# The end of a two-layer transformer kernel: identity products moved into TensorE's waits, tanh signalled in halves, the last scaling on three engines

## The chip, the cores and the metric

The kernel runs on one core of one Trainium2 chip. The metric is the time of one execution in microseconds of device time; lower is better. The time before is a median of three runs.

## The reference, cut to what matters

Two post-norm layers act on a sequence x of 16 batches of 256 tokens with 128 features. Layer 0 is a windowed attention and a mixture of 16 experts of which four are used for each token; layer 1 is an attention with 16 heads of 8 and, in place of a feed-forward, a recurrence over the batches. The change touches only the last steps of layer 1:

```
def step(c, xt):                       # one step for each of the 16 batches
    ft = sigmoid(xt @ wf.T + c @ uf.T + bf)
    it = sigmoid(xt @ wi.T + c @ ui.T + bi)
    gt = tanh(xt @ wc.T + c @ uc.T + bc)
    return ft * c + it * gt, None
c_final, _ = lax.scan(step, c0, x)
h = tanh(einsum('tbi,oi->tbo', x, wo) + c_final @ uo.T + bo)
x = layernorm(x + h)                   # over the 128 features, no scale or shift
```

Everything that can be worked out batch by batch (x @ wo.T + bo) is ready before the recurrence ends. Only c_final @ uo.T, the same for every batch, has to wait for it, and tanh, the sum and the normalisation of all 4096 tokens stand behind it.

## The kernel before, in words

Tokens lie on the 128 partitions, so a batch is two tiles of 128 tokens by 128 features. Each engine has its own instruction stream and waits on counted semaphores. The attention of layer 1 is one software pipeline over batches: `attention_loop` calls `attention(b, par)` for b from -1 to 17, and each call has eight steps p = 0 to 7. In call b the scores and exponentials belong to batch b (with maxima for b + 1 and projections for b + 2), the norm and the transposes of the normalised rows x3 to batch b - 1, and the gates of the recurrence to batch b - 2. The calls b = 16 (written B in the code) and b = 17 therefore have little left to do: the end of batch 15's attention and the last two steps of the recurrence.

In call 16 TensorE's order is: the values product at p = 0 (line 947), transposes of its result at p = 1 (967), transposes of the attention output `otok` at p = 2 (980), the output projection at p = 3 (991), the gates of batch 14 at p = 4 and p = 6 (1034, 1035, 1038), and the transposes of x3 at p = 7 (1006). VectorE normalises batch 15 between p = 3 and p = 7 (1540 to 1563), with GpSimd raising the variance to the power -0.5 (612). In call 17 `last_gates` makes the gates of batch 15: first the products with x3T (1047, 1049), then, when the state is there, those with c2 (1053). VectorE forms the final state c2 (1609 to 1612).

The output of the recurrence before its tanh, x @ wo.T + bo, is kept in `xo_all` in SBUF. To add c_final @ uo.T to it in PSUM, TensorE multiplies `xo_all` by the identity into the eight PSUM banks: `outputs_in(c)` does that for a group c of four batches (banks 2c and 2c + 1, called halves), with two products of 512 columns, each of which appears as two passes in the trace. These are the identity products, line 1071. `state_in(c)` then adds the product of the final state on top (line 1078) and signals `h_full` once for the group. Before the change `outputs_in(0)` and `outputs_in(1)` stand at p = 5 of call 16, `outputs_in(2)` in the middle of `last_gates`, and `outputs_in(3)` between the state products of groups 1 and 2.

After that four groups of eight tiles go through this chain: ScalarE takes tanh of both banks of a group in one instruction (line 1270); VectorE adds it to x (1634, `squared`), takes mean and variance of the eight tiles (84, 91, 93, 94); GpSimd raises to the power -0.5 (732); VectorE refines the result and makes the shift (105 to 109, 1641, `scales`); ScalarE scales each tile (1275); SyncE stores it (486). VectorE does the sum and statistics of group c + 1 before the refinement of group c. In the last group ScalarE scales four tiles and VectorE four (1645), and each part has a store of its own.

Of the kernel before, what the change touches and what calls it, by code (L numbers as in the profile page):

```python
# [9 lines left out]
ACT = mybir.ActivationFunctionType  # L10
ALU = mybir.AluOpType

B, N, D = 16, 256, 128
# [99 lines left out]
def build(nc, t, out):  # L113
    ctx = ExitStack()
    with ctx:
# [175 lines left out]
        def rows_of(b):  # L291
# [13 lines left out]
            b2_mm xg_in0 xg_in1 xg_in2 xg_in3 tin_mm xgT_ready wA_ready wB_ready up_mm hid_ready dn_mm yrow_ready ys_out0 ys_out1  # L305
            cw_in lora_mm c_set cleared mrow_in to_full to_free st_full exps1 s_full max_done pv_full o_free full0 full1 free0 free1 a1_ready parts_ready
            qkd_out stk zeros_out nm_ready x2_ready x2_kept x3_ready x3_kept gate_act scan_done
            yk_in0 yk_in1 gates_in weighed comb_done var2_ready pow2_ready posc_ready xo_kept h_full fin_dve var3_ready pow3_ready scale_ready h_act fin_ready out_done""".split()
        s = {n: sem(n) for n in names}


# [62 lines left out]
        def _(sp):  # L374
# [115 lines left out]
                sp.wait_ge(s["fin_ready"], c + 1)  # L490
                store(8 * c, 8)
            sp.wait_ge(s["fin_ready"], GROUPS)
            store(8 * GROUPS - 8, 4)
            sp.wait_ge(s["fin_dve"], 1)
            store(8 * GROUPS - 4, 4)
            sp.wait_ge(s["out_done"], 16 * (GROUPS + 1))

        @block.gpsimd
        def _(pool):
# [230 lines left out]
            for c in range(GROUPS):  # L730
                pool.wait_ge(s["var3_ready"], c + 1)
                g.tensor_tensor(rstd2[:, c, :], ve2[:, c, :], minus_half[:, :], ALU.pow).then_inc(s["pow3_ready"], 1)

        @block.tensor
        def _(pe):
# [189 lines left out]
            def attention(b, par, steps=range(8)):  # L925
                nxt = (par + 1) % 3
                for p in steps:
# [11 lines left out]
                    if p % 2 == 0 and has(b, off):  # L939
                        need(pe, "exps1", 8 * b + p)  # L940
                        need(pe, "o_free", 4 * b + (p // 2 - 1))
                        need(pe, "to_free", 4 * b + (p // 2 - 1))
                        vpar = par if off == 0 else (par + 2) % 3
                        for jt in range(TT):
                            for r in range(4):
                                hd = 4 * j + r
                                last = mm(OB[32 * r:32 * r + 32, 0:N], v32[:, vpar, jt, hd, :], pc[:, hd // 2 % 4, r % 2, jt, :],  # L947
                                          start=(jt == 0), stop=(jt == TT - 1))
                        last.then_inc(s["pv_full"], 1)
                    if p == 4 and has(b, -2):  # L950
                        if isinstance(b, int) and b == B + 1:
                            last_gates(b)
                        else:
                            need(pe, "scan_done", b - 1)
                            need_x2T_x3T(pe, b)
                            gates(b, GA)
                    if p == 5 and isinstance(b, int) and b == B:
                        outputs_in(0)
                        outputs_in(1)
                    if p == 6 and has(b, -2) and not (isinstance(b, int) and b == B + 1):  # L960
                        gates(b, GB)
                    if p == 5 and has(b, 1):
# [1 line left out]
                    if p % 2 == 1 and has(b, off):  # L964
                        need(pe, "o_free", 4 * b + (p - 1) // 2)
                        for it in range(TT):
                            last = nc.tensor.transpose(TO[:, it * 128:(it + 1) * 128], oTc[:, it * 128:(it + 1) * 128], ident[:, :])
                        last.then_inc(s["to_full"], 1)
                    if p == 1 and has(b, 0):
                        maxima_T(b, TMB, 1, 2 * b + 2)  # L970
                    if p == 1 and has(b, 2):
# [4 lines left out]
                    if p == 2 and has(b, -1):  # L976
                        need_free(pe, b, TOT)
                        need(pe, "to_free", 4 * b)
                        for it in range(TT):
                            last = nc.tensor.transpose(shared(TOT)[:, it * 128:(it + 1) * 128], otok[:, it, :], ident[:, :])  # L980
                        last.then_inc(s[f"full{TOT[0]}"], 1)
                    if p == 3 and has(b, 1):
                        need_free(pe, b, VP)
                        for jt in range(TT):
                            last = mm(shared(VP)[:, jt * D:(jt + 1) * D], x2T[:, nxt, jt * 128:(jt + 1) * 128], cw[:, 2, :], start=True, stop=True)
                        last.then_inc(s[f"full{VP[0]}"], 1)
# [7 lines left out]
                    if p == 7 and (has(b, 3) or has(b, -1)):  # L994

                        need_free(pe, b, TX)
                        if isinstance(b, int) and b == -2:
                            need(pe, f"free{QK[0]}", tally[QK[0]].before(b, QK[1] + 1))
                        if has(b, 3):
                            need(pe, "x2_ready", b + 4)  # L1000
                            for it in range(TT):
                                last = nc.tensor.transpose(shared(TX, b)[:, it * 128:(it + 1) * 128], x2c[:, it, :], ident[:, :])
                        if has(b, -1):
                            need(pe, "x3_ready", b)
                            for it in range(TT):
                                last = nc.tensor.transpose(shared(TX, b)[:, N + it * 128:N + (it + 1) * 128], x3c[:, it, :], ident[:, :])
                        last.then_inc(s[f"full{TX[0]}"], 1)

            def scores(b, p, nxt):

# [30 lines left out]
            def last_gates(b):  # L1041

                need_x2T_x3T(pe, b)
                parts = (GA, 0, 0), (GA, 1, 1), (GB, 0, 2)
                for use, n, k in parts:
                    need_free(pe, b, use)
                    mm(shared(use)[:, n * N:(n + 1) * N], gw[:, k, :], x3T[:, :], start=(n == 0), stop=False)
                for it in range(TT):
                    mm(shared(GB)[:, N + it * D:N + (it + 1) * D], x3T[:, it * 128:(it + 1) * 128], gw[:, 3, :], start=False, stop=False)
                outputs_in(2)  # L1050
                need(pe, "scan_done", b - 1)
                for use, n, k in parts:
                    last = mm(shared(use)[:, n * N:(n + 1) * N], gu[:, k, :], c2[:, :], start=False, stop=(n == 1 or use == GB))
                    if n == 1 or use == GB:
                        last.then_inc(s[f"full{use[0]}"], 1)

            def outputs_in(c):

                need(pe, "xo_kept", 4 * (c + 1))
                if c == 0:  # L1060
                    need(pe, "exps1", 8 * B)
                if c in (1, 2):
                    need(pe, "max_done", H1 * B)
                if c == 2:
                    need(pe, "o_free", 4 * B)
                    need(pe, "to_free", 4 * B)
                if c == 3:
                    for k in range(2):
                        need(pe, f"free{k}", tally[k].before(B + 2))
                for half in range(2):  # L1070
                    mm(bank[2 * c + half][:, :], ident[:, :], xo_all[:, 8 * c + 4 * half:8 * c + 4 * half + 4, :].rearrange("q t d -> q (t d)"), start=True, stop=False)

            def state_in(c):

                wo3 = gu[:, 3, :].rearrange("q (o d) -> q o d", o=1).to_broadcast([128, 2, D])
                for half in range(2):
                    for it in range(TT):
                        last = mm(bank[2 * c + half].rearrange("q (k i d) -> q k i d", k=2, i=TT)[:, :, it, :], c2[:, it * 128:(it + 1) * 128], wo3, start=False, stop=(it == TT - 1))
                last.then_inc(s["h_full"], 1)

            for n in range(NT + 2):
                tile(n)
# [9 lines left out]
            pe.wait_ge(s["scan_done"], B + 1)  # L1092
            state_in(0)
            state_in(1)
            outputs_in(3)
            state_in(2)
            state_in(3)

# [1 line left out]
        def _(act):  # L1100
# [165 lines left out]
                    weigh_ahead(-2, n - 119)  # L1266
            attention_loop(act, attention)
            for c in range(GROUPS):
                act.wait_ge(s["h_full"], c + 1)
                sc.activation(xo_all[:, 8 * c:8 * c + 8, :].rearrange("q t d -> q (t d)"), psum[:, 1024 * c:1024 * c + 1024], ACT.Tanh).then_inc(s["h_act"], 1)  # L1270
            for c in range(GROUPS):
                act.wait_ge(s["scale_ready"], c + 1)
                for k in range(8 if c < GROUPS - 1 else 4):
                    x = x_all[:, 8 * c + k, :]
                    last = sc.activation(x, x, ACT.Identity, scale=rstd2[:, c, k:k + 1], bias=shift2[:, c, k:k + 1])
                last.then_inc(s["fin_ready"], 1)
# [2 lines left out]
        def _(dve):  # L1279
# [350 lines left out]
            def squared(c):  # L1630

                x, h = x_all[:, 8 * c:8 * c + 8, :], xo_all[:, 8 * c:8 * c + 8, :]
                dve.wait_ge(s["h_act"], c + 1)
                v.tensor_tensor(x, x, h, ALU.add)
                v.drain()
                moments(v, x, 8, st2, mv2[:, c], nh2[:, c, :], ve2[:, c, :]).then_inc(s["var3_ready"], 1)

            def scales(c):
# [1 line left out]
                refine(v, rstd2[:, c, :], nh2[:, c, :], u2[:, :])  # L1640
                v.scalar_tensor_tensor(shift2[:, c, :], mv2[:, c, :, 0], -1.0, rstd2[:, c, :], ALU.mult, ALU.mult).then_inc(s["scale_ready"], 1)
                if c == GROUPS - 1:
                    for k in range(4, 8):
                        x = x_all[:, 8 * c + k, :]
                        last = v.tensor_scalar(x, x, mv2[:, c, k, 0:1], rstd2[:, c, k:k + 1], ALU.subtract, ALU.mult)
                    last.then_inc(s["fin_dve"], 1)
# [63 lines left out]
```

## Time and profile before

| what | value |
|---|---|
| median of 3 runs | 1423.19 us (1420.87 to 1427.43) |
| span of the profiled execution | 1445.1 us; no other time of that execution is recorded |
| TensorE busy in the span | 1272.4 us (88%), VectorE 1014.5, ScalarE 931.4, GpSimd 770.7 |
| mean granted TensorE clock | 0.960 of 2.4 GHz |
| from the start of call 16 (line 947 at 1393.37) to the end | 51.7 us |
| from the first state product (line 1078 at 1415.20) to the end | 29.9 us |

Times in the profile count from the first instruction of the execution. Engines are PE (TensorE matmul), PEld (its weight loads), DVE (VectorE), ACT (ScalarE), POOL (GpSimd) and SP (SyncE). The end of a matmul in the trace is modelled and holds its latency, so that one matmul may begin before the one ahead of it has ended.

### The profile page before, as it was taken

What the parts mean: (1) busy time and instruction counts of PE and PEld (TensorE: products, weight loads), DVE (VectorE), ACT (ScalarE), POOL (GpSimd) and SP (SyncE); (2) the same over time, 40 slices, a digit from 0 to 9 for tenths busy, and PEclk for the clock granted to TensorE, in tenths of its full rate; (3) what the DMA queues carried; (4) which work ended last, traced back from release to release, by engine and by line L of the source; (5) the groups of instructions that cost most, each with busy time, mean ns of one, the idle gap of its engine ahead of it and who ended that gap; (6) DMA issues with size and microseconds to landing.
All of it is one profiled execution on the core that took longest, in us unless ns stands there. A gap on an engine that the chain in (4) does not pass through costs nothing.

```text
span 1445.1 us, 36685 instructions
## 1 busy us (share of the span) xinstructions
PE 1272.4 (88%) x9756; PEld 971.6 (67%) x9756; DVE 1014.5 (70%) x3763; ACT 931.4 (64%) x2825; POOL 770.7 (53%) x981
## 2 busy tenths in 40 slices
PE   7999999999999999984899998996787788788973
PEld 3777776777777777764899998993455455455652
DVE  2677777777777777775677776766787677678835
ACT  5878777777777778772465665653565555556644
POOL 1557777777777777775222121235466666664132
PEclk9999999999999999997899999997899989999997
DMA  9612222221112222221222223222323223222102
GB/s 340 206 60 74 73 73 73 73 73 54 47 51 72 69 71 71 73 74 58 62 71 82 77 82 90 81 79 65 80 58 78 67 53 85 58 61 64 36 1 59
DMA packets 149016, 110.98 MB, mean 77 GB/s; under 512 B 12833, under 2 KB 137249, under 8 KB 148770
## 3 DMA queue, kind: packets, MB, share of 16 engines
q1 hardware_dynamic: 139842, 92.45, 22.0%
q0 software_dynamic: 8192, 16.79, 4.1%
q8 instruction: 46, 0.75, 0.2%
q14 instruction: 72, 0.59, 0.1%
q10 hardware_dynamic: 864, 0.39, 0.1%
HBM read 47.27 MB, written 61.93 MB: 76 GB/s over the span
## 4 chain that ended last, share of the span: by engine, by line
PE 60%; DVE 10%; issue 8%; ACT 7%; another core or an unknown queue 4%; DMA 3%; SPq 3%; DVEq 3%; ACTq 1%; POOL 0%; POOLq 0%
PE psum L911 9%; PE psum L922 8%; PE psum L798 6%; PE psum L835 6%; PE psum L853 5%; PE psum L746 4%; PE psum L815 3%; PE psum L753 3%; PE psum L947 3%; PE psum L747 3%; ACT wall L1183 2%; PE psum L935 2%; PE psum L1018 2%; ACT P L1153 2%
## 5 line engine op out<-in xcount | busy, mean ns | idle before, releaser
L554 POOL TENSOR_SCALAR P<-P,rinv 128x192 f32<-128x192 f32 (+1 forms) x384 | 308.5, 816 | 158.7 <-DVE rinv L1335 151.7
L1153 ACT ACTIVATE P<-shifted,least 128x192 f32<-128x192 f32 (+1 forms) x512 | 240.2, 470 | 100.6 <-DVE least L1321 99.1
L1175 ACT ACTIVATE hid<-psum,wA 128x128 f32<-128x128 f32 x576 | 164.4, 368 | 123.8 <-PE psum L911 120.2
L1512 DVE TENSOR_REDUCE mx<-psum 128x2 f32<-128x512 f32 x256 | 165.2, 687 | 66.4 <-PE psum L1018 42.3
L1321 DVE CUSTOM_DVE_ANT_0 shifted<-psum,band 128x192 f32<-128x192 f32 (+1 forms) x512 | 168.9, 385 | 27.5 <-PE psum L798 27.2
L598 POOL DMA_INDIRECT yk<-xs,posc x128 | 125.6, 981 | 107.4 <-DVE wA L1473 57.6
L1183 ACT ACTIVATE wall<-psum 128x1024 f32<-128x1024 f32 x128 | 130.8, 1022 | 65.7 <-PE psum L935 47.5
L911 PE MATMUL psum<-xgT,wA 128*128 128x128 f32 x1152 | 156.0, 279 | 2.0 <-ACT hid L1175 1.4
L922 PE MATMUL psum<-wB,hid 128*128 128x128 f32 x1152 | 152.6, 276 | 0.0
L911 PEld LDWEIGHTS psum<-xgT,wA 128*128 128x128 f32 x1152 | 143.3, 195 | 3.2 <-ACT hid L1175 1.8
L835 PEld LDWEIGHTS psum<-ident,P 128*128 128x128 f32 x1024 | 117.6, 141 | 35.8 <-issue 29.4
L544 POOL DMA_INDIRECT xs<-x1c,pos x120 | 120.3, 1002 | 39.1 <-issue 35.1
L922 PEld LDWEIGHTS psum<-wB,hid 128*128 128x128 f32 x1152 | 140.6, 193 | 0.0
L835 PE MATMUL psum<-ident,P 128*128 128x128 f32 x1024 | 134.9, 275 | 3.6 <-POOL P L554 1.5
L798 PE MATMUL psum<-kT,qT 64*128 64x192 f32 (+1 forms) x1024 | 131.5, 375 | 0.6 <-DVE least L1321 0.6
L853 PE MATMUL psum<-PT,V 128*64 128x256 f32 (+1 forms) x1024 | 111.0, 359 | 0.7 <-DVE PT L1309 0.7
L798 PEld LDWEIGHTS psum<-kT,qT 64*128 64x128 f32 x1024 | 80.2, 186 | 38.6 <-issue 36.9
L1153 ACT ACTIVATION_READ_ACCUMULATOR P<-shifted,least 128x1 f32 x512 | 95.9, 187 | 0.0
L1473 DVE COPY wA<-wall 128x516 f32 x144 | 63.0, 437 | 41.5 <-ACT hid L1175 28.0
L1309 DVE COPY PT<-psum 128x448 f32<-128x448 f32 x128 | 79.1, 618 | 16.9 <-PE psum L853 7.3
L746 PE MATMUL psum<-hT,wg 128*128 (+1 forms) x256 | 88.9, 429 | 1.4 <-ACT kT L1110 0.9
L1476 DVE COPY wB<-wall 128x640 f32 x144 | 74.2, 515 | 20.9 <-DVE yrow L1502 1.5
(261 smaller groups left out, 2537.0 us busy)
## 6 DMA issues: line engine op xcount, KB each, us to landing
xs<-zrow SPq DMA_DIRECT2D x34, 1024.0 KB
xg<-xs SPq DMA_DIRECT2D x144, 64.0 KB, 1.8
xs<-yrow SPq DMA_DIRECT2D x144, 64.0 KB
wall<-in_wall SPq DMA_DIRECT2D x1, 8232.0 KB, 36.3
qkd<-parts SPq DMA_DIRECT2D x64, 96.0 KB
kst<-qkd SPq DMA_DIRECT2D x22, 128.0 KB
qst<-qkd SPq DMA_DIRECT2D x22, 128.0 KB
wall<-qkd SPq DMA_DIRECT2D x20, 128.0 KB
```

Source lines behind the costliest of these rows:

```text
L554: g.tensor_scalar(x, x, rinv[:, par, n:n + 1], None, ALU.mult).then_inc(s["pn_ready"], 1)
L746: mm(J[:, 0:N], wg[:, r * 128:(r + 1) * 128], tok, start=True, stop=True)
L798: last = mm(bk[:, c0:c0 + w], qT[64 * h:64 * h + 64, p, it * 128:(it + 1) * 128], kT[64 * h:64 * h + 64, p, 0:w], start=True, stop=True)
L835: last = nc.tensor.transpose(bk[:, c0:c0 + 128], P[:, par1, it, h, jt * 128:(jt + 1) * 128], ident[:, :])
L853: last = mm(OTB[64 * h:64 * h + 64, k * N + c0:k * N + N], V[:, jt, r * 128 + 64 * h:r * 128 + 64 * h + 64], PT[:, k, h, keys], start=(jt ...
L911: mm(up(n, f), wA[:, n % 4, f * 128:(f + 1) * 128], xgT[:, n % 4, :], start=True, stop=True).then_inc(s["up_mm"], 1)
L922: last = mm(DN[n % 2][:, 0:D], hid[:, m, f, :], wB[:, m, f * D:(f + 1) * D], start=(f == 0), stop=(f == FC - 1))
L1153: last = sc.activation(P[:, par, it, h, 0:w], shifted[:, par, it, h, 0:w], ACT.Exp, scale=-1.0, bias=least[:, par, n:n + 1], accum_out=row ...
L1175: sc.activation(hid[:, n % 4, f, :], up(n, f), ACT.Gelu, bias=wA[:, n % 4, F + f:F + f + 1]).then_inc(s["hid_ready"], 1)
L1183: sc.activation(pc[:, p % 4, :, :, :].rearrange("q h j n -> q (h j n)"), ST, ACT.Exp, scale=SCALE1).then_inc(s["exps1"], 1)
L1321: v.tensor_tensor_reduce(out=shifted[:, par, it, h, 0:w], in0=bk[:, c0:c0 + w], in1=band[:, it, 0:w], scale=-SCALE0, scalar=3.0e38, op0=AL ...
L1512: v.tensor_reduce(out=mx[:, :, h], in_=SB[(par + 1 + h) % 3].rearrange("q (i n) -> q i n", i=TT), axis=mybir.AxisListType.X, op=ALU.max).t ...
```

## The change

The call `outputs_in(c)` becomes `outputs_in(c, half)`, one product of 512 columns. The four products of groups 0 and 1 leave p = 5 of call 16 and stand, one each, behind the steps of p = 0, 1, 2 and 7 of the same call; the two of group 2 leave the middle of `last_gates` and stand behind its last product. `state_in` signals each half. ScalarE takes tanh bank by bank and signals each, and VectorE adds in two halves, each behind its own signal. In the last group ScalarE scales tiles 0 and 1, VectorE 2 to 5, GpSimd 6 and 7; the two stores are of six and of two tiles, the second behind a new semaphore `fin_pool`.

```
@@ sync
             sp.wait_ge(s["fin_ready"], GROUPS)
-            store(8 * GROUPS - 8, 4)
             sp.wait_ge(s["fin_dve"], 1)
-            store(8 * GROUPS - 4, 4)
+            store(8 * GROUPS - 8, 6)
+            sp.wait_ge(s["fin_pool"], 1)
+            store(8 * GROUPS - 2, 2)
@@ gpsimd, at its end
+            pool.wait_ge(s["scale_ready"], GROUPS)
+            for k in range(6, 8):
+                x = x_all[:, 8 * GROUPS - 8 + k, :]
+                last = g.tensor_scalar(x, x, mv2[:, GROUPS - 1, k, 0:1], rstd2[:, GROUPS - 1, k:k + 1], ALU.subtract, ALU.mult)
+            last.then_inc(s["fin_pool"], 1)
@@ tensor, attention
                         last.then_inc(s["pv_full"], 1)
+                        if isinstance(b, int) and b == B and p == 0:
+                            outputs_in(0, 0)
...
-                    if p == 5 and isinstance(b, int) and b == B:
-                        outputs_in(0)
-                        outputs_in(1)
...
                         last.then_inc(s["to_full"], 1)
+                        if isinstance(b, int) and b == B and p == 1:
+                            outputs_in(0, 1)
...
                         last.then_inc(s[f"full{TOT[0]}"], 1)
+                        if isinstance(b, int) and b == B:
+                            outputs_in(1, 0)
...
                         last.then_inc(s[f"full{TX[0]}"], 1)
+                        if isinstance(b, int) and b == B:
+                            outputs_in(1, 1)
@@ tensor, last_gates
-                outputs_in(2)
                 need(pe, "scan_done", b - 1)
...
+                for half in range(2):
+                    outputs_in(2, half)
@@ tensor, state_in
-                last.then_inc(s["h_full"], 1)
+                    last.then_inc(s["h_full"], 1)
@@ scalar
-                act.wait_ge(s["h_full"], c + 1)
-                sc.activation(xo_all[:, 8 * c:8 * c + 8, :].rearrange("q t d -> q (t d)"), psum[:, 1024 * c:1024 * c + 1024], ACT.Tanh).then_inc(s["h_act"], 1)
+                for half in range(2):
+                    act.wait_ge(s["h_full"], 2 * c + half + 1)
+                    first = 8 * c + 4 * half
+                    sc.activation(xo_all[:, first:first + 4, :].rearrange("q t d -> q (t d)"), bank[2 * c + half], ACT.Tanh).then_inc(s["h_act"], 1)
...
-                for k in range(8 if c < GROUPS - 1 else 4):
+                for k in range(8 if c < GROUPS - 1 else 2):
@@ vector, squared
-                dve.wait_ge(s["h_act"], c + 1)
-                v.tensor_tensor(x, x, h, ALU.add)
+                for half in range(2):
+                    dve.wait_ge(s["h_act"], 2 * c + half + 1)
+                    v.tensor_tensor(x[:, 4 * half:4 * half + 4, :], x[:, 4 * half:4 * half + 4, :], h[:, 4 * half:4 * half + 4, :], ALU.add)
@@ vector, scales
-                    for k in range(4, 8):
+                    for k in range(2, 6):
```

## Rows read from the trace of the kernel before

**Rows 1.** The page's first line.

```profile
span 1445.1 us, 36685 instructions
```

**Rows 2.** Timeline, call 16: start, length, engine, line, count, idle before and releaser.

```profile
1393.37 1.07 PE L947 MATMUL psum<-wall,v 128*32 128x256 f32 x16 [0.47 <-ACT wall L1183]
1394.95 0.44 PE L967 MATMUL psum<-ident,oTc 128*128 128x128 f32 x2 [0.50 <-ACT oTc L1187]
...
1396.17 0.41 PE L980 MATMUL psum<-ident,otok 128*128 128x128 f32 x2 [0.79 <-DVEq L1596]
...
1397.14 1.20 PE L991 MATMUL psum<-cw,oT 128*128 128x128 f32 x4 [0.57 <-ACT oT L1190]
...
1398.38 0.42 DVE L1540 TENSOR_TENSOR sums<-psum,x_all 128x256 f32<-128x256 f32 x1 [2.38 <-PE psum L991]
...
1401.98 0.60 DVE L1563 TENSOR_SCALAR x3c<-sums,mv,rstd 128x128 f32<-128x128 f32 x2
...
1406.75 0.44 PE L1006 MATMUL psum<-ident,x3c 128*128 128x128 f32 x2 [0.84 <-ACT wall L1209]
...
1407.66 1.56 PE L1047 MATMUL psum<-x3T,gw 128*128 128x256 f32 x6 [0.47 <-ACT x3T L1220]
```

**Rows 3.** Chain that ended last, from the gates to the last gates: start, length, what.

```profile
1401.17 3.43 PE psum L1071 x8
1404.60 0.43 PE psum L1034 x2
...
1405.47 0.46 PE psum L1038 x4
...
1409.67 1.72 PE psum L1071 x4
...
1412.29 0.47 ACT tf L1204
```

**Rows 4.** Stretches of 1 us: busy time by engine, then PEclk (granted clock), DMA.

```profile
1396.00:1397.00 1.00, 0.41 (x2) 0.20 (x2) 0.00 (x0) 0.38 (x1) 0.66 (x1) 1.00 0.00 0
1397.00:1398.00 1.00, 0.86 (x4) 0.89 (x5) 0.00 (x0) 0.00 (x0) 0.00 (x0) 0.52 0.00 0
...
1401.00:1402.00 1.00, 1.00 (x4) 0.51 (x3) 0.50 (x4) 0.79 (x2) 0.24 (x1) 1.00 0.03 8
```

**Rows 5.** Timeline, from the final state to the first sum.

```profile
1415.20 3.72 PE L1078 MATMUL psum<-gu,c 128*128 128x256 f32 x16 [2.52 <-DVE c L1612]
1417.23 1.02 ACT L1270 ACTIVATE wall<-psum 128x1024 f32<-128x1024 f32 x1 [3.47 <-PE psum L1078]
1418.36 1.23 DVE L1634 TENSOR_TENSOR x_all<-x_all,wall 128x1024 f32<-128x1024 f32 x1 [3.21 <-ACT wall L1270]
```

**Rows 6.** Timeline, earlier calls: the projection of line 991, and instructions over 512 columns.

```profile
1339.43 0.60 ACT L1201 ACTIVATE parts<-psum 128x512 bf16<-128x512 f32 x1 [0.97 <-PE psum L975]
...
1340.09 0.68 DVE L1573 TENSOR_TENSOR rest<-psum,parts 128x512 f32<-128x512 f32 x1
...
1381.99 0.66 PE L991 MATMUL psum<-cw,oT 128*128 128x128 f32 x4
```

**Rows 7.** A stretch of 10 us in the groups' chain, columns as in rows 4.

```profile
1420.00:1430.00 10.00, 4.09 (x18) 3.04 (x16) 9.26 (x50) 5.00 (x10) 4.19 (x2) 0.89 0.00 1
```

**Rows 8.** Timeline, the last scalings on ScalarE and VectorE.

```profile
1436.42 4.72 ACT L1275 ACTIVATE x_all<-x_all,shift,rstd 128x128 f32<-128x128 f32 x12 [1.50 <-DVE shift L1641]
...
1438.15 1.11 DVE L1645 TENSOR_SCALAR x_all<-x_all,mv,rstd 128x128 f32<-128x128 f32 x4
```

**Rows 9.** Stretches of 0.5 us at the end; the last two columns are DMA share and GB/s.

```profile
1440.00:1440.50 0.50, 0.00 (x0) 0.00 (x0) 0.00 (x0) 0.50 (x2) 0.00 (x0) 0.50 0.00 0
1440.50:1441.00 0.50, 0.00 (x0) 0.00 (x0) 0.00 (x0) 0.50 (x2) 0.00 (x0) 0.50 0.83 253
...
1444.00:1444.50 0.50, 0.00 (x0) 0.00 (x0) 0.00 (x0) 0.00 (x0) 0.00 (x0) 0.50 0.43 122
```

**Rows 10.** Costliest groups: line, engine, shapes, count, busy us, mean ns, idle before.

```profile
L554 POOL TENSOR_SCALAR P<-P,rinv 128x192 f32<-128x192 f32 (+1 forms) x384 | 308.5, 816 | 158.7 <-DVE rinv L1335 151.7
```

More of the change, by code:

```diff
@@ L307, in build @@
             qkd_out stk zeros_out nm_ready x2_ready x2_kept x3_ready x3_kept gate_act scan_done
-            yk_in0 yk_in1 gates_in weighed comb_done var2_ready pow2_ready posc_ready xo_kept h_full fin_dve var3_ready pow3_ready scale_ready h_act fin_ready out_done""".split()
+            yk_in0 yk_in1 gates_in weighed comb_done var2_ready pow2_ready posc_ready xo_kept h_full fin_dve fin_pool var3_ready pow3_ready scale_ready h_act fin_ready out_done""".split()
         s = {n: sem(n) for n in names}
@@ L1055, in last_gates, with outputs_in @@
                         last.then_inc(s[f"full{use[0]}"], 1)
-            def outputs_in(c):
+                for half in range(2):
+                    outputs_in(2, half)
+            def outputs_in(c, half):
                 need(pe, "xo_kept", 4 * (c + 1))
-                if c == 0:
+                if (c, half) == (0, 0):
                     need(pe, "exps1", 8 * B)
-                if c in (1, 2):
+                if (c, half) in ((1, 0), (2, 0)):
                     need(pe, "max_done", H1 * B)
-                if c == 2:
+                if (c, half) == (2, 0):
                     need(pe, "o_free", 4 * B)
                     need(pe, "to_free", 4 * B)
-                if c == 3:
+                if (c, half) == (3, 0):
                     for k in range(2):
                         need(pe, f"free{k}", tally[k].before(B + 2))
-                for half in range(2):
-                    mm(bank[2 * c + half][:, :], ident[:, :], xo_all[:, 8 * c + 4 * half:8 * c + 4 * half + 4, :].rearrange("q t d -> q (t d)"), start=True, stop=False)
+                mm(bank[2 * c + half][:, :], ident[:, :], xo_all[:, 8 * c + 4 * half:8 * c + 4 * half + 4, :].rearrange("q t d -> q (t d)"), start=True, stop=False)
             def state_in(c):
@@ L1094, in _ @@
             state_in(1)
-            outputs_in(3)
+            for half in range(2):
+                outputs_in(3, half)
             state_in(2)
@@ L1632, in squared @@
                 x, h = x_all[:, 8 * c:8 * c + 8, :], xo_all[:, 8 * c:8 * c + 8, :]
-                dve.wait_ge(s["h_act"], c + 1)
-                v.tensor_tensor(x, x, h, ALU.add)
+                for half in range(2):
+                    dve.wait_ge(s["h_act"], 2 * c + half + 1)
+                    v.tensor_tensor(x[:, 4 * half:4 * half + 4, :], x[:, 4 * half:4 * half + 4, :], h[:, 4 * half:4 * half + 4, :], ALU.add)
                 v.drain()
```

## The prediction

> **What bounds the kernel now.** I read the page first. TensorE is busiest over the span, but the change touches only the last 52 us, so shares of the whole say nothing here: the question is which wait ends last at the end. For that I read the chain of waits, then the timeline of calls 16 and 17, then the clock by stretches, and last the DMA stretches.
>
> In the chain the reader is to see that the identity products themselves stand on it, twice: the four of groups 0 and 1 with 3.43 us and the two of group 2 with 1.72 us [rows 3]. TensorE works in order, so the gates of batch 14 (line 1034) and the last c2 products (line 1053) stand behind them though they need nothing of them. One product of 512 columns is 3.43 / 4 = 0.86 us. Around them TensorE waits: 0.50 us ahead of line 967, 0.79 ahead of 980, 0.57 ahead of 991, 0.47 ahead of 1047 [rows 2], and 2.52 us ahead of the state products [rows 5]. After those the chain is VectorE's, busy 9.26 of 10 us [rows 7], then ScalarE's last scalings [rows 8], then the stores [rows 9].
>
> **Step 1: four products into four waits.** The waits of rows 2 sum to 2.33 us and the products to 3.43, so taken by the ends of the rows 1.10 us stays uncovered. But ends hold latency. Four passes of line 1038 take 0.46 us on the chain [rows 3], so two passes of line 967 should hold the array for about 0.23, and its row says 0.44 [rows 2]: about 0.2 us of each end is no obstacle to the next matmul. With that I go along. Line 967 starts about 0.3 us late. The 0.86 behind it fits in 0.79 + 0.2, so line 980 is late by the same 0.3. The product behind 980 outlasts 0.57 + 0.2 by about 0.1, so line 991 starts 0.4 late (bounds: 0, if the first is hidden, and 0.7 by the ends). Behind the delayed instructions on TensorE are only the gates; who waits is VectorE, for 967 and 991.
>
> Line 991 took 1.20 us because the granted clock fell from 1.00 to 0.52 at 1397, that is from 2.4 to 1.2 GHz, after a microsecond in which TensorE was busy 0.41 us [rows 4]. At full clock the same four products took 0.66 [rows 6]. The products now stand in just those idle places, so I take the full clock: line 1540 starts at 1398.38 + 0.4 - 0.54 = 1398.24, and x3c, which ended at 1401.98 + 0.60 = 1402.58, ends at 1402.44.
>
> The Trainium skill says in "TensorE: Matmul & The Clock Gate", Part 1, that throttled is the default state and activity releases it. The fall in rows 4 agrees. The same rule speaks against the change too, since it takes a dense run of eight passes out from in front of the gates: by it the sum could be rival 3's instead.
>
> Meanwhile TensorE ends line 991's passes at about 1397.54 + 0.45, does the gates GA (four rows of 0.43, 1.72) and at once GB (0.43 + 0.43 + 0.46 = 1.32) and is done at 1401.0. The transposes of x3c, line 1006, were held not by x3c but by GB: they started 1406.75, which is 0.82 after line 1038's end at 1405.93 [rows 2, 3]. That condition is now met at 1401.0 + 0.82 = 1401.9, before x3c. So what is late next is VectorE's norm, and line 1006 starts about 0.1 after 1402.44, at 1402.55 instead of 1406.75. The fourth product behind it outlasts its wait by about 0.2, so line 1047 starts at 1402.55 + 0.91 + 0.2 = 1403.66 instead of 1407.66: **4.0 us earlier** (bounds 3.5 to 4.2). Line 1053 follows 1047 by its six passes of 0.43 / 2 and 1049's four of 0.46 together, 1.75 us. The state that it needs is ready by then: it takes three VectorE operations over 256 columns behind x3c, 0.42 us each by line 1540's row.
>
> **Step 2: two products behind the last gates.** They leave the chain, **1.7 us earlier**, and cost nothing as long as the 2.52 us of waiting for c2 [rows 5] cover their 1.72. Were that cover gone they would cost the 1.72 again. Together the first state product starts 5.7 us earlier.
>
> **Step 3: tanh and the sum in halves.** From the first state product to the end of the first sum it was 1418.36 + 1.23 - 1415.20 = 4.39 us [rows 5]. Group 0's eight passes were signalled 2.03 us after that start; half of them, four passes of 0.43 / 2, end 0.86 earlier, at 1.17. No row shows a tanh over 512 columns: a copy of that size took 0.60 [rows 6], the tanh over 1024 took 1.02, and 0.65 lies between them, nearer the like-sized row. VectorE's operation over 512 took 0.68 [rows 6]. The second half decides: 2.03 + 0.65 + 0.11 to VectorE + 0.68 = 3.47, so **0.9 us earlier** (bounds 0.55, with a tanh of 1.02, and 1.0). In each of the other three groups VectorE pays a second start: by the rows 2 x 0.68 - 1.23 = 0.13, so 0.4 at most; neighbouring instructions overlap a little, and nothing lies below 0. I take **0.3 us later**. VectorE waits for no tanh in these groups, so halves buy nothing there. ScalarE's four extra tanh and TensorE's extra signals lie beside VectorE's work.
>
> **Step 4: the last scaling.** ScalarE does ten tiles instead of twelve in 4.72 us, 0.39 each, and so ends 0.79 earlier [rows 8]. VectorE has four as before. GpSimd has no such row; a scaling over 192 columns took it 0.82 [rows 10], so two last at most about 1.6 and starting with VectorE's, end at 1438.15 + 1.6 = 1439.8 on the old time scale, before ScalarE's 1440.35. But the stores run without a gap: data begins to move in the half microsecond from 1440.50 at 253 GB/s and stops in that from 1444.00 at 122 [rows 9], about 3.6 us for 1 MB. This is group 2's store and, right behind it, group 3's. Group 2's waits for ScalarE's first eight tiles, which nothing shortens. So the earlier third part only waits longer behind it: **0** (bounds: 0.8 earlier if the two stores had a gap that the rows hide; for GpSimd to cost anything it would have to be later than the data of the six tiles, over 2 us from here).
>
> **Sum.** -4.0 - 1.7 - 0.9 + 0.3 + 0 = -6.3 us against the profiled execution, whose span is 1445.1 [rows 1] and would be 1438.8. That span lies 21.9 us above the median of the runs; no row of the end says where, so I carry the difference over: 1423.2 - 6.3 = 1416.9 us, 0.44% faster. About 0.5%, 7.1 us, is what can be told from no change, so the forecast lies just inside it.
>
> **Rivals.**
>
> 1. *The forecast*, clock full in the new end and low in the old one as profiled: 1416.9. Chance 0.5.
>
> 2. *The old clock falls only at times.* What fell at 1397 needn't fall in every execution; for it speaks that 2.52 us of idleness ahead of the state products brought no fall: their 16 passes took 3.72 us, 0.23 each [rows 5], as at full clock. Without the fall line 991 and GA last 0.66 + 1.72 = 2.4 us instead of the 4.03 from 1397.14 to 1401.17 [rows 2, 3], so 1.6 of step 1's gain is none. The gain is 4.7 us and the time 1418.5. Chance 0.25.
>
> 3. *The other side: the new clock is low.* With the dense runs gone, the clock stays at 1.2 GHz from line 991 to group 2's state products. Then the gates, 3.0 us of passes, take 3.0 more and hold line 1006 by about that; 1047 to the first four passes of 1053, 2.6 us, take 2.6 more; and the products from group 0 to group 2 (four runs of 1.72, or 6.9) take 6.9 more, of which VectorE's own pace hides about 4, leaving 3. Sum 8.6 less 6.3: 2.3 slower, 1425.5. It decides once more than 6.3 of these 8.6 come about. Against it: the products fill the idle places. Chance 0.04.
>
> 4. *More than forecast.* The stores do have a gap and give up to 0.8; or the timed runs of before have the clock low in the state products too, after the 2.52 us of idleness that step 2 fills, where the eight passes ahead of the first tanh would cost 1.7 more. 7.1 to 8.8 us, so 1414.4 to 1416.1. Chance 0.21.
>
> **How the numbers follow.** The point is rival 1's. Its own bounds (3.5 to 4.2, 1.7, 0.55 to 1.0, 0 to 0.4, 0 to 0.8) run from 5.4 to 7.7 us, or 1415.5 to 1417.8. The range takes in rivals 2 and 4, and some 2 us on either side for medians of runs that themselves spread over 6.6 us: 1412.5 to 1420.5. Only rival 3 and odd runs are left out. Faster by over 0.5% is below 1416.1: most of rival 4 and a third of rival 1, 0.34. Slower by over 0.5% needs more than even rival 3: 0.02. The rest, 0.64, is within.
>
> **What would show it.** Right: on the chain no line 1071 between the gates of calls 16 and 17, line 1006 released by x3c, line 1053 directly behind 1049, PEclk 1.00 from 1393 to the state products, two sums of about 0.68 in place of 1.23, and DMA without a gap at the end, as long as before. Wrong: a PEclk of 0.50 there; line 967, 991 or 1047 late by a full 0.86; a c2 wait that no longer covers 1.72; GpSimd's two tiles after the data of the other six.

## The result and the profile after

| | before | after |
|---|---|---|
| median, 7 runs of each | 1424.79 us (1420.87 to 1430.76) | 1418.6 us (1416.01 to 1421.02) |
| ratio | | 0.9947, 95% interval 0.9927 to 0.9968 |
| median when timed again, 14 and 9 runs | 1427.47 us (1421.02 to 1430.17) | 1420.56 us (1416.31 to 1425.57) |
| ratio | | 0.9951, interval 0.9934 to 0.9968 |
| span of the profiled execution | 1445.1 us | 1416.9 us |
| tail: from call 16's values product to the end of the span | 51.70 us | 45.34 us |

The kernel is faster by 0.5%: the medians differ by 6.2 us, and by 6.9 when timed again. Forecast were 6.3 us and a median of 1416.9 us, where 1418.6 was measured. The spans of the two profiled executions differ by 28 us, but only 6.4 of these lie where the change is. In the profile of before the values product of call 16 started at 1393.4, in the profile of after at 1371.5, and in the twelve further profiles of this study, of kernels that are the same up to there, at 1368.5 to 1378.5. The clock shows a part of it. These are stretches of 100 us of the attention loop, before and then after (start and end, busy time of PE, PEld, DVE, ACT and POOL, granted clock, DMA share, GB/s):

```profile
1100.00:1200.00 100.00, 81.47 (x662) 53.34 (x666) 73.04 (x217) 56.74 (x117) 64.98 (x88) 0.91 0.28 66
1200.00:1300.00 100.00, 79.96 (x665) 52.66 (x658) 68.33 (x206) 57.34 (x122) 66.26 (x88) 0.92 0.25 62
```

```profile
1100.00:1200.00 100.00, 81.21 (x708) 55.98 (x707) 79.29 (x234) 62.86 (x131) 73.05 (x97) 0.98 0.29 71
1200.00:1300.00 100.00, 84.19 (x746) 58.63 (x748) 82.56 (x238) 65.71 (x135) 67.28 (x89) 0.98 0.28 69
```

With 0.91 and 0.92 against 0.98 the lower clock accounts for at most some 13 of the 22 us between the two values products (an estimate: 0.07 and 0.06 of 100 us each); where the rest comes from is left open. So the execution of before that was profiled first was an unlucky one, slower in code that the change doesn't touch. Where a run's own time and span are both known they lie 1.8 us apart (1425.57 and 1423.8, say), so a span of 1445.1 stands for a time near 1447, above all of before's 21 runs. From here on the tail is compared, not the span.

**Call 16.** The timeline of the kernel after, beside [rows 2]; line 953 is the values product (947 before), 1082 the identity products (1071), 972, 987 and 1000 are 967, 980 and 991, 1015 the transposes of x3c (1006), 1058 the last gates (1047):

```profile
1371.51 1.07 PE L953 MATMUL psum<-wall,v 128*32 128x256 f32 x16 [0.48 <-ACT wall L1195]
...
1372.51 1.12 PE L1082 MATMUL psum<-wall,ident 128*128 128x512 f32 x2
...
1373.48 0.38 PE L972 MATMUL psum<-ident,oTc 128*128 128x128 f32 x2
...
1373.69 1.02 PE L1082 MATMUL psum<-wall,ident 128*128 128x512 f32 x2
...
1374.64 0.41 PE L987 MATMUL psum<-ident,otok 128*128 128x128 f32 x2
...
1374.89 1.02 PE L1082 MATMUL psum<-wall,ident 128*128 128x512 f32 x2
...
1375.75 0.61 PE L1000 MATMUL psum<-cw,oT 128*128 128x128 f32 x4
...
1376.40 0.42 DVE L1554 TENSOR_TENSOR sums<-psum,x_all 128x256 f32<-128x256 f32 x1 [1.93 <-PE psum L1000]
...
1380.01 0.60 DVE L1577 TENSOR_SCALAR x3c<-sums,mv,rstd 128x128 f32<-128x128 f32 x2
...
1380.75 0.41 PE L1015 MATMUL psum<-ident,x3c 128*128 128x128 f32 x2 [1.36 <-DVE x3c L1577]
...
1381.00 1.02 PE L1082 MATMUL psum<-wall,ident 128*128 128x512 f32 x2
...
1381.86 1.46 PE L1058 MATMUL psum<-x3T,gw 128*128 128x256 f32 x6
```

Counted from the values product, the output projection starts at 4.24 instead of 3.77, late by 0.47; the transposes of x3c at 9.24 instead of 13.38, and what released them is x3c, no longer a copy on ScalarE; the last gates at 10.35 instead of 14.29, 3.94 earlier. The clock in these microseconds, beside [rows 4]:

```profile
1374.00:1375.00 1.00, 1.00 (x5) 0.39 (x4) 0.39 (x3) 0.00 (x0) 0.81 (x2) 1.00 0.00 0
1375.00:1376.00 1.00, 1.00 (x6) 0.50 (x5) 0.00 (x0) 0.38 (x1) 0.00 (x0) 1.00 0.00 0
```

TensorE is busy throughout these two microseconds, at 2.4 GHz.

**The last gates.** The chain that ended last in the kernel after, beside [rows 3]: no line 1082 stands between the products with x3T (1058, 1060) and those with c2 (1063).

```profile
1382.02 1.29 PE psum L1058 x6
1383.32 0.45 PE psum L1060 x4
1383.76 0.88 PE psum L1063 x4
1384.67 0.47 ACT tf L1216
```

**From the final state to the first sum.** The timeline, beside [rows 5]:

```profile
1384.90 1.88 PE L1082 MATMUL psum<-wall,ident 128*128 128x512 f32 x4
...
1387.58 3.72 PE L1089 MATMUL psum<-gu,c 128*128 128x256 f32 x16 [0.81 <-DVE c L1626]
1388.75 0.60 ACT L1284 ACTIVATE wall<-psum 128x512 f32<-128x512 f32 x1 [2.60 <-PE psum L1089]
1389.45 1.49 DVE L1649 TENSOR_TENSOR x_all<-x_all,wall 128x512 f32<-128x512 f32 x2 [1.92 <-ACT wall L1284]
```

The two products of group 2 fit in the wait, of which 0.81 us is left. A tanh over 512 columns takes 0.60 us. The first sum ends 3.36 us after the first state product (1389.45 + 1.49 - 1387.58) instead of 4.39.

**The end.** The timeline, beside [rows 8]:

```profile
1408.19 3.95 ACT L1289 ACTIVATE x_all<-x_all,shift,rstd 128x128 f32<-128x128 f32 x10 [1.57 <-DVE shift L1656]
...
1409.92 1.20 DVE L1660 TENSOR_SCALAR x_all<-x_all,mv,rstd 128x128 f32<-128x128 f32 x4
1410.12 1.70 POOL L737 TENSOR_SCALAR x_all<-x_all,mv,rstd 128x128 f32<-128x128 f32 x2 [1.04 <-DVE shift L1656]
```

And stretches of half a microsecond, beside [rows 9]:

```profile
1412.00:1412.50 0.50, 0.00 (x0) 0.00 (x0) 0.00 (x0) 0.14 (x1) 0.00 (x0) 0.50 0.32 95
...
1415.50:1416.00 0.50, 0.00 (x0) 0.00 (x0) 0.00 (x0) 0.00 (x0) 0.00 (x0) 0.50 0.90 267
1416.00:1416.50 0.50, 0.00 (x0) 0.00 (x0) 0.00 (x0) 0.00 (x0) 0.00 (x0) 0.50 0.04 10
```

Between the first and the last of these the transfers don't pause. This is the busy share of the DMA engines, in tenths, in 40 equal slices from 1410 to 1417:

```profile
DMA  0000000000000699999999999999999999200000
```

ScalarE's part of the last group ends earlier, GpSimd's two tiles take 1.70 us and end before it, and yet from the start of group 2's scaling to the end it is 8.7 us as before (1445.1 - 1436.42, 1416.9 - 1408.19).

### The profile page after: what moved, and what is told of

Same layout as the page of the kernel before. It is cut to its first block, busy times and chain, and to the rows that moved or that the text cites. A ratio compares the mean times of both kernels' runs of the same rounds, so it can differ in the third digit from the quotient of the medians.

```text
span 1416.9 us, 36694 instructions
## 1 busy us (share of the span) xinstructions
PE 1261.3 (89%) x9756; PEld 969.5 (68%) x9756; DVE 1021.7 (72%) x3767; ACT 931.6 (66%) x2827; POOL 774.8 (55%) x983
## 4 chain that ended last, share of the span: by engine, by line
PE 25%; DMA 11%; SPq 6%; DVE 5%; issue 2%; DVEq 1%; ACT 1%; ACTq 0%; POOL 0%; POOLq 0%
PE psum L917 9%; PE psum L928 9%; DMA qst<-qkd 4%; DMA wall<-qkd 3%; SPq L454 3%; DMA qkd<-parts 2%; SPq L439 2%; SPq L456 1%; PE psum L1029 1%; PE psum L905 1%; PE psum L941 1%; DVE mx L1526 1%; DVE parts L1593 1%; PE psum L981 1%; PE psum L953 1%
## 5 line engine op out<-in xcount | busy, mean ns | idle before, releaser
L859 PEld LDWEIGHTS psum<-PT,V 128*64 128x64 f32 x1024 | 69.2, 139 | 31.4 <-issue 9.5
```

Of the source, the lines that this page charges most:

```text
L859: last = mm(OTB[64 * h:64 * h + 64, k * N + c0:k * N + N], V[:, jt, r * 128 + 64 * h:r * 128 + 64 * h + 64], PT[:, k, h, keys], start=(jt ...
```

## The experiments

The theory to test was that each part is worth what the prediction gave it, and that the clock in the old waits comes on top. Every kernel is told by its tail, one profile for each run. The first four each undo one part of the changed kernel.

**Part 1 undone, twice.** The four `outputs_in` calls leave the waits and stand at p = 5 again:

```diff
-                        if isinstance(b, int) and b == B and p == 0:
-                            outputs_in(0, 0)
...
+                    if p == 5 and isinstance(b, int) and b == B:
+                        for c in range(2):
+                            for half in range(2):
+                                outputs_in(c, half)
```

> The changed kernel with its first part alone undone: the four identity products of groups 0 and 1 stand at p = 5 of call 16 again. Measured by the tail, from the start of call 16's values product to the end of the span: 51.7 us before, 45.4 after. My theory (the products leave the chain, and their being in the waits keeps the clock up): the tail is 49.4 if the granted clock falls at line 1000 and the gates as it did in the profile of before, 47.8 if it does not. Rival (the first part gains by the clock alone): 47.0 with the fall, 45.4 without it.

> The changed kernel with the first part alone undone, a second time; its first profile had no fall of the clock and a tail of 47.8 us. The waits of call 16 are as empty as in the kernel before, where the clock fell there in three profiles of three. If that comes and goes with the execution: 47.8 without it, 49.2 or so with it; the state products, whose wait is filled, run at full clock in either case (first sum 3.4 us after the first of them).

Tails: 47.77 and 47.76 us, no fall of the clock in either. The place of the products alone is worth 2.43 us. The timeline of the first:

```profile
1375.43 0.68 PE L998 MATMUL psum<-cw,oT 128*128 128x128 f32 x4 [0.57 <-ACT oT L1198]
...
1377.68 3.60 PE L1078 MATMUL psum<-wall,ident 128*128 128x512 f32 x8
...
1383.42 0.44 PE L1013 MATMUL psum<-ident,x3c 128*128 128x128 f32 x2 [0.84 <-ACT wall L1217]
```

Here the waits are as empty as in the kernel before, the projection takes 0.68 us as at full clock, and the transposes wait for the copy on ScalarE again.

**Part 2 undone, twice.**

```diff
+                for half in range(2):
+                    outputs_in(2, half)
                 need(pe, "scan_done", b - 1)
...
-                for half in range(2):
-                    outputs_in(2, half)
```

> The changed kernel with the second part alone undone: group 2's two identity products stand ahead of the last c2 products again. My theory: on the chain with all of their 1.7 us, so the tail is 47.1 and the first state product starts 17.8 us after call 16's values product instead of 16.1. Rival (they were hidden anyway, behind the wait for the state): 45.4 and 16.1.

> The changed kernel with the second part alone undone, a second time. Its first profile had a tail of 48.7 us: 1.7 for the place of the products, and 1.6 because the clock fell to 1.2 GHz at the first state product, after 2.5 us without work. If that fall comes and goes with the execution, the tail is 47.1 or 48.7; if the emptied wait always brings it, 48.7 again.

Tails: 48.68 and 47.06 us. In both the first state product starts 17.79 us after the values product instead of 16.07: 1.72 for the place. The other 1.6 us of the first stand behind that start, where neither theory had put anything. Its timeline and its clock:

```profile
1388.74 5.34 PE L1088 MATMUL psum<-gu,c 128*128 128x256 f32 x16 [2.52 <-DVE c L1625]
```

```profile
1387.00:1388.00 1.00, 0.00 (x0) 0.00 (x0) 0.87 (x3) 0.30 (x2) 0.52 (x1) 1.00 0.00 0
1388.00:1389.00 1.00, 0.26 (x1) 0.27 (x2) 0.68 (x1) 0.00 (x0) 0.40 (x1) 0.83 0.00 0
1389.00:1390.00 1.00, 1.00 (x3) 0.82 (x4) 0.00 (x0) 0.00 (x0) 0.00 (x0) 0.50 0.06 16
```

The wait for the state is empty again, 2.52 us long; at its end the clock falls to 1.2 GHz, 16 passes take 5.34 us instead of 3.72, and the first sum ends 4.97 us after the first of them instead of 3.36. In the second execution the same wait, as empty, passes without a fall:

```profile
1386.27 3.72 PE L1088 MATMUL psum<-gu,c 128*128 128x256 f32 x16 [2.52 <-DVE c L1625]
```

**Part 3 undone.**

```diff
-                for half in range(2):
-                    act.wait_ge(s["h_full"], 2 * c + half + 1)
...
+                act.wait_ge(s["h_full"], 2 * c + 2)
+                sc.activation(xo_all[:, 8 * c:8 * c + 8, :].rearrange("q t d -> q (t d)"), psum[:, 1024 * c:1024 * c + 1024], ACT.Tanh).then_inc(s["h_act"], 1)
...
+                dve.wait_ge(s["h_act"], c + 1)
+                v.tensor_tensor(x, x, h, ALU.add)
```

> The changed kernel with the third part alone undone: tanh and the sum of each group in one piece. My theory: the first sum ends 4.4 us after the first state product instead of 3.4, and the three later groups get back 0.1 us each, so the tail is 46.1. Rival (the split costs VectorE in each group as much as it gains once): 45.4 or less.

Tail 45.95 us, 0.61 more. The first sum ends 1.03 later (4.39 after the first state product, 3.36 in the changed kernel), and the three groups that follow give back 0.4.

**Part 4 undone.**

```diff
-            store(8 * GROUPS - 8, 6)
-            sp.wait_ge(s["fin_pool"], 1)
-            store(8 * GROUPS - 2, 2)
+            store(8 * GROUPS - 4, 4)
...
-                for k in range(8 if c < GROUPS - 1 else 2):
+                for k in range(8 if c < GROUPS - 1 else 4):
```

> The changed kernel with the fourth part alone undone: ScalarE scales four tiles of the last group, VectorE four, GpSimd none, and the stores are of four tiles each. My theory: the two last stores still move their 1 MB without a gap from about 4.4 us after the start of group 2's scaling, so the tail stays at 45.4 within 0.2. Rival (a gap between the stores hides in the half-microsecond stretches): up to 46.2.

Tail 45.32 us: the last scaling on three engines is worth nothing. The data of the two last stores moves without a gap here too, so there was none that it could have closed.

**The kernel before, twice more.** With the changed kernel's tail the parts undone sum to 50.1 us at full clock, but the first profile of before had 51.7.

> The kernel before, unchanged, for a second profile. The parts undone one by one sum to a tail of 45.34 + 2.43 + 1.72 + 0.61 = 50.1 us at full clock. My theory (the clock falls in the waits of some executions and not of others): 50.1 if it stays at 2.4 GHz, 51.7 if it falls at the output projection and the gates, as in the first profile, 51.7 if it falls at the state products instead, as where the second part was undone. Rival (the fall belongs to this order of instructions): the fall is at the output projection again, and the tail 51.7.

> The kernel before, unchanged, for a third profile; the same numbers as for the second: 50.1 without a fall of the clock, 51.7 with one.

Tails: 54.73 and 53.24 us, above both numbers. In both of these executions the clock fell twice, in call 16 and at the state products. Of the first of them, the timeline and then the clock:

```profile
1374.21 1.20 PE L991 MATMUL psum<-cw,oT 128*128 128x128 f32 x4 [0.56 <-ACT oT L1190]
...
1393.38 5.41 PE L1078 MATMUL psum<-gu,c 128*128 128x256 f32 x16 [2.52 <-DVE c L1612]
```

```profile
1372.00:1373.00 1.00, 0.22 (x3) 0.04 (x1) 0.49 (x3) 0.00 (x0) 0.91 (x2) 0.97 0.00 0
1373.00:1374.00 1.00, 0.65 (x2) 0.25 (x2) 0.00 (x0) 0.31 (x1) 0.50 (x1) 0.50 0.00 0
...
1394.00:1395.00 1.00, 1.00 (x4) 0.82 (x3) 0.00 (x0) 0.00 (x0) 0.00 (x0) 0.50 0.08 16
```

It fell at 1373, among the waits of call 16, and at 1393.4, where the state products begin. The clock of the second, whose values product started at 1370.74 and its state products at 1392.64:

```profile
1375.00:1376.00 1.00, 1.00 (x5) 0.82 (x5) 0.67 (x3) 0.00 (x0) 0.00 (x0) 0.58 0.00 0
...
1393.00:1394.00 1.00, 1.00 (x3) 0.81 (x3) 0.00 (x0) 0.00 (x0) 0.00 (x0) 0.50 0.08 16
```

To the first state product it is 20.22 us at full clock (18.50 with part 1 undone, 1.72 more for part 2); by what the profiles took beyond this, the first fall cost 1.6 us in the first profile, 3.0 in the second and 1.7 in the third. From there to the first sum it is 4.39 at full clock, as in the first profile, where the clock didn't fall there; in the other two the second fall cost 1.7 and 1.5. From the first sum to the end all three took 25.5 us, so that all by which the three tails, 51.70, 54.73 and 53.24, lie above 50.1 stands in the two stretches in which the clock fell.

**All old places, and most waits filled.**

```diff
+                    if p == 5 and isinstance(b, int) and b == B:
+                        for c in range(2):
+                            for half in range(2):
+                                outputs_in(c, half)
...
-                            outputs_in(0, 0)
+                            outputs_in(0, 0, True)
...
+                for half in range(2):
+                    outputs_in(2, half, True)
                 need(pe, "scan_done", b - 1)
```

> The changed kernel with every identity product of groups 0 to 2 in its old place and most waits filled as well: the four real products of groups 0 and 1 stand at p = 5, three products whose result is overwritten stand behind p = 0, 1 and 2, two more such products stand in the middle of the last gates, and group 2's real ones behind the last c2 products. TensorE does five products more than it needs. My theory (a product costs its 0.86 us where it stands on the chain, and the clock stays up wherever the waits are filled): no fall of the clock up to the last state product, the output projection 4.2 us and the first state product 20.7 us after the values product, tail 49.9, less than the kernel before had in any profile (51.7, 53.2, 54.7). Rival (falls of the clock come with the execution, filled waits or not): 51.5 to 54.

Tail 49.85 us, the first state product at 20.60, no fall of the clock in either wait. TensorE does five products more than in the kernel before and all six of the old places are on the chain; part 3 is in it with its 0.6 us. Even with these 0.6 added, 50.5, this tail is shorter than each of before's three, though 0.4 longer than the 50.1 that the kernel before would have at full clock. It is one profile, and the two with part 1 undone kept the clock in call 16 with empty waits, so it can't show by itself that the filling did it. The one time on record for this kernel, 1428.41 us, shows no gain over before's.

**The changed kernel timed again.**

> The changed kernel itself, unchanged, timed in five rounds beside the kernel before. My theory: at full clock the change is worth 50.1 - 45.3 = 4.8 us, and what the clock takes from the kernel before in its waits, 1.6 to 4.6 us in the three profiles, comes on top, so the mean is 6.3 to 9.4 us, a ratio of 0.9934 to 0.9956. Rival (the change is worth what the first profile showed, 6.3 us, or 4.8 without its fall): 0.9956 to 0.9966.

0.9951, interval 0.9934 to 0.9968. The estimate lies with the theory, 0.9934 to 0.9956; the interval excludes neither the theory nor the rival. Its profile had a tail of 45.33 us, again without a fall.

**Two versions that go on.** In the first the store of group 2 goes out in two parts as ScalarE finishes them; in the second VectorE takes three tiles of group 2. Both split tanh and sum in group 0 alone. The core of the second:

```diff
+            sp.wait_ge(s["fin_dve"], 1)
+            store(8 * GROUPS - 11, 3)
+            sp.wait_ge(s["fin_ready"], GROUPS - 1)
+            store(8 * GROUPS - 16, 5)
...
+                for k in range((8, 8, 5, 2)[c]):
...
+                if c >= GROUPS - 2:
+                    for k in range(*((5, 8), (2, 6))[c - GROUPS + 2]):
```

> The changed kernel, with tanh and sum in halves for the first group alone, the store of group 2 in two of four tiles each as soon as ScalarE has them, and in the last group one tile on ScalarE, five on VectorE, two on GpSimd. My theory: the three later groups get back 0.3 us in all, and as the end is the 3.6 us of data behind the start of group 2's store, an earlier start by 1.6 us moves the end by about 1.4: tail 43.6. Rival (the last scalings or the issue of four stores bind instead of the data): 44.5 to 45.

> The changed kernel with tanh and sum in halves for the first group alone, and group 2 scaled by two engines: VectorE takes its last three tiles while it waits for GpSimd's power, and they have a store of their own; ScalarE takes five. The last group is as in the changed kernel. My theory: ScalarE is through with group 2 after 2.0 us instead of 3.2, so its data and the last group's, which follow without a gap, end about 1.2 us earlier, and three unsplit sums give back 0.4: tail 43.0 to 43.7, 1.7 to 2.3 below the changed kernel. Rival (VectorE's three tiles hold up the last group's refinement and take back what they give): 44.9 or more.

Tails: 44.02 and 43.07 us. The first fell short of 43.6: ScalarE's second half of group 2 is no earlier, and between the two halves' data the DMA engines stood still for half a microsecond. The second came out as forecast. Its timeline and DMA stretches:

```profile
1411.49 0.85 DVE L1668 TENSOR_SCALAR x_all<-x_all,mv,rstd 128x128 f32<-128x128 f32 x3
1411.60 2.80 ACT L1295 ACTIVATE x_all<-x_all,shift,rstd 128x128 f32<-128x128 f32 x7 [1.50 <-DVE shift L1664]
1412.52 0.17 DVE L105 TENSOR_TENSOR u<-rstd 128x8 f32<-128x8 f32 x1 [0.18 <-POOL rstd L737]
```

```profile
1413.00:1413.50 0.50, 0.00 (x0) 0.00 (x0) 0.42 (x3) 0.50 (x2) 0.00 (x0) 0.50 0.41 122
1413.50:1414.00 0.50, 0.00 (x0) 0.00 (x0) 0.50 (x3) 0.50 (x3) 0.47 (x1) 0.50 0.89 267
1414.00:1414.50 0.50, 0.00 (x0) 0.00 (x0) 0.50 (x2) 0.41 (x2) 0.50 (x2) 0.50 0.02 4
1414.50:1415.00 0.50, 0.00 (x0) 0.00 (x0) 0.03 (x1) 0.00 (x0) 0.50 (x1) 0.50 0.81 236
```

VectorE's three tiles lie in its wait for GpSimd's power, of which 0.18 us is left. The gap at 1414.0 lies inside group 2: before it the two stretches moved 194 KB (half a microsecond each at 122 and 267 GB/s), which is VectorE's three tiles of 64 KB, and ScalarE's five come behind it. ScalarE ends them about 1.2 us earlier than it ended eight, and from 1414.5 only 13 tiles instead of 16 are left to move, without a gap: some 0.7 us less at the same rate. With the 0.4 of the unsplit sums that makes the 2.3 us. Timed, this version stands at 1417.62 us (6 runs) against 1427.47, ratio 0.9927, interval 0.9908 to 0.9947. By its tail it is 2.3 us faster than the changed kernel; the intervals of the two ratios still overlap.

## Why the prediction was right, point by point

- **Step 1** (4.0 us): 3.94 at the last gates in the two first profiles. Of the 4.0 the prediction had put 1.6 down to the clock and so 2.4 to the place; the place measured 2.43. Line 1000 is late by 0.47 where 0.4 was given, within the bounds of 0 and 0.7, and line 1015 waits for x3c, as forecast.
- **Step 2** (1.7): 1.72 for the place, covered by the wait with 0.81 to spare. That filling the wait may also keep the clock up for the state products stood only in rival 4.
- **Step 3** (0.9 less 0.3): 1.03 less 0.42. The tanh was given as 0.65 and took 0.60; splitting costs the later groups 0.42 in all, where 0.4 was given as the most. The sum, 0.6, is the same because the two errors cancel.
- **Step 4** (0): 0.0. GpSimd's two tiles took 1.70 us where 1.6 was given as the most, from a row whose mean mixes two shapes; they still ended before ScalarE's part, and the transfers of group 2 were in front of them.
- **Sum**: 6.3 forecast, 6.36 between the two first tails. But the measured 6.2 and 6.9 us between medians, 0.53% and 0.49% by the ratios, are not this sum confirmed: the sum rests on one profile with one fall of the clock. At full clock the change is worth 50.1 - 45.34 = 4.8 us; the three tails of before lie 6.4, 9.4 and 7.9 above that of after. The term that was mis-sized is the clock's: 1.6 us in the forecast, 1.6, 4.6 and 3.1 in the profiles. That the total came so close is in part luck: the prediction worked from the profile that lost least to the clock, and the 6.2 and 6.9 us between the medians lie at the low end of the 6.4 to 9.4 between the tails.
- **The rivals.** Rival 2, no fall, gave 4.7 us, close to the 4.8 that the parts are worth at full clock, but no profile of before was without a fall. Rival 3, the new clock low, did not come about in these profiles: in no profile with the waits of call 16 filled (nine, of seven kernels) did the clock fall there, and in none with group 2's products in the wait for the state (nine, too) did it fall at the state products. Rival 4 was half right: no gap at the stores, but the clock fell at the state products in two of before's three profiles. What spoke against it, that 2.52 us of idleness had brought no fall, came from one execution; the prediction used it in favour of rival 2.

With the waits empty the clock fell in call 16 in three profiles of before and in neither of the two with part 1 undone, and at the state products in three of five; with the waits filled it fell in none of nine at either place. Were the filling without effect, three falls among 14 profiles would all lie among the five with empty waits in 10 of 364 cases, about 3%. So it is supported that filled waits keep the clock up, but not shown beyond doubt. What decides over a fall in a wait left empty stays open: executions with the same work and the same waits at that place fell and did not. One rival is untested for call 16: the two profiles with empty waits and no fall come from other chips (1 and 11) than the second and third of before (14); for the first the chip isn't on record. On chip 14 alone both profiles with empty waits there had the fall and neither of the two with filled ones; at the state products falls came on chips 1 and 14. By "TensorE: Matmul & The Clock Gate", Part 1, of the Trainium skill, throttled is the default and activity releases it; these profiles agree, with every fall in the tail behind a stretch in which TensorE waited (busy 0.22 of the microsecond before the fall at 1373, and idle for 2.52 us before those at the state products).

## What to carry to other kernels

Work that an in-order engine does early, and that the next step on the chain doesn't need, can cost up to its whole length there (here all of 1.72 us for two products, 2.43 of 3.43 for four, as another wait then ended last); move it into that engine's waits, and count the waits from the end of the array's work rather than from the modelled end of the row. On TensorE a filled wait seems to have a second worth that one profile can't size, since the clock falls in some executions and not in others: take several profiles and compare the stretch that is changed, not the span. At the end of a kernel look for what starts the last data moving, and for how much is left to move from there; making earlier what queues behind it brought nothing here.

## What the hardware showed that was not expected

- The same code, profiled three times, had tails of 51.7, 53.2 and 54.7 us, all of the spread in the two stretches in which the granted clock fell from 2.4 to 1.2 GHz, 1.5 to 3.0 us a fall.
- Five identity products without use, 0.86 us each, put into the waits left a tail, in the one profile taken, shorter than that of the kernel before in each of its profiles (49.85 us, 0.6 of the difference by part 3).
- GpSimd scaled a tile of 128 x 128 in 0.85 us beside VectorE, whose four tiles then took 1.20 us; without GpSimd they took 1.11, in the kernel before and with part 4 undone.
